# Cross-attention on one core: the start-up with quartered weight loads, the first context chunk turned ahead of the queries, and five filling products

## The edit

The two weights are loaded at the start in pieces of pairs 0-1, 2-3 and 4-7 in place of two halves (0-3, 4-7). A is merged for heads 0 to 3 from the first pieces; the second pieces (`wqT 1`, `wkT 1`) are turned after that, and heads 4 to 7 (`A 2`, `A 3`) are merged only after the first tile's scores. The first context chunk (`ctxT 0`) is turned before the queries of q 0. The filling products at the very start are 5 and not 8. ScalarE reads out `wkT 1`, as well as `wkT 0`.

```diff
-WARM_UP, KEEP_WARM = 8, 3
+WARM_UP, KEEP_WARM = 5, 3
...
-    early_bank = {("wqT", 0): T1_BANK, ("wkT", 0): 2, ("xT", 0): 3, ("A", 0): 0, ("A", 1): T0_BANK, ("A", 2): 4,
-                  ("A", 3): PV_BANK, ("q", 0): 3, ("ctxT", 0): 1, ("ctxT", 1): 2, ("ctxT", 2): T1_BANK,
-                  ("s", 0, 0): T0_BANK, ("s", 0, 1): 1, ("s", 0, 2): 3, ("wqT", 1): 2, ("wkT", 1): T1_BANK}
+    WPAIRS = [range(0, 2), range(2, 4), range(4, 8)]
+    early_bank = {("wqT", 0): T1_BANK, ("wkT", 0): 2, ("xT", 0): 3, ("A", 0): 0, ("A", 1): T0_BANK,
+                  ("wqT", 1): 4, ("wkT", 1): PV_BANK, ("ctxT", 0): 1, ("q", 0): 3, ("ctxT", 1): 2, ("ctxT", 2): T1_BANK,
+                  ("s", 0, 0): T0_BANK, ("s", 0, 1): 1, ("s", 0, 2): 3, ("A", 2): 4, ("A", 3): PV_BANK,
+                  ("wqT", 2): 2, ("wkT", 2): T1_BANK}
...
-    BY_ACT = [("wkT", 0), ("A", 1), ("A", 3), ("A", 5), ("wvT", 0), ("M", 0), ("M", 2)]
+    BY_ACT = [("wkT", 0), ("wkT", 1), ("A", 1), ("A", 3), ("A", 5), ("wvT", 0), ("M", 0), ("M", 2)]
...
+        def pairs_of(e):
+            return range(4 * e[1], 4 * e[1] + 4) if e[0] == "wvT" else WPAIRS[e[1]]
...
         def _(sp):
-            sp.dma_start(w_in[:, 0:WHALF], w_q[:, 0:WHALF]).then_inc(wq_loaded[0], 16)
+            piece = [slice(P * pairs.start, P * pairs.stop) for pairs in WPAIRS]
+            sp.dma_start(w_in[:, piece[0]], w_q[:, piece[0]]).then_inc(wq_loaded[0], 16)
             sp.dma_start(x_in[:, 0, :], x[0]).then_inc(x_first_loaded, 16)
+            sp.dma_start(w_in[:, piece[1]], w_q[:, piece[1]]).then_inc(wq_loaded[1], 16)
+            sp.dma_start(wk_in[:, piece[1]], w_k[:, piece[1]]).then_inc(wk_loaded[1], 16)
             load_rest(sp, 0)
             sp.wait_ge(ctx_loaded, 64)
-            sp.dma_start(w_in[:, WHALF:], w_q[:, WHALF:]).then_inc(wq_loaded[1], 16)
-            sp.dma_start(wk_in[:, WHALF:], w_k[:, WHALF:]).then_inc(wk_loaded[1], 16)
+            sp.dma_start(w_in[:, piece[2]], w_q[:, piece[2]]).then_inc(wq_loaded[2], 16)
+            sp.dma_start(wk_in[:, piece[2]], w_k[:, piece[2]]).then_inc(wk_loaded[2], 16)
...
-            sp.wait_ge(start_filled, filled(("wqT", 1)))
+            sp.wait_ge(start_filled, filled(("wqT", 2)))
...
-                    pe.wait_ge(*copied(("wqT", n // 4)))
-                    pe.wait_ge(*copied(("wkT", n // 4)))
+                    pe.wait_ge(*copied(("wqT", min(n // 2, 2))))
+                    pe.wait_ge(*copied(("wkT", min(n // 2, 2))))
...
         def _(act):
-            act.dma_start(wk_in[:, 0:WHALF], w_k[:, 0:WHALF]).then_inc(wk_loaded[0], 16)
+            first_piece = slice(0, P * WPAIRS[0].stop)
+            act.dma_start(wk_in[:, first_piece], w_k[:, first_piece]).then_inc(wk_loaded[0], 16)
             load_full(act, 0)
```

More of the change, by code:

```diff
@@ L323, in cross_attention @@
         x_first_loaded, x_loaded, wv_loaded = sem("x_first_loaded"), sem("x_loaded"), sem("wv_loaded")
-        wq_loaded = [sem(f"wq_loaded{i}") for i in range(2)]
-        wk_loaded = [sem(f"wk_loaded{i}") for i in range(2)]
+        wq_loaded = [sem(f"wq_loaded{i}") for i in range(len(WPAIRS))]
+        wk_loaded = [sem(f"wk_loaded{i}") for i in range(len(WPAIRS))]
         fc_loaded, rows_loaded, ctx_loaded = sem("fc_loaded"), sem("rows_loaded"), sem("ctx_loaded")
@@ L446, in place @@
                 return (A[:, heads_of(e), :], 1.0 / TEMPERATURE) if kind == "A" else (M[:, heads_of(e), :], 1.0)
-            return (wkT if kind == "wkT" else wT)[:, 4 * n:4 * n + 4, :], 1.0
+            pairs = pairs_of(e)
+            return (wkT if kind == "wkT" else wT)[:, pairs.start:pairs.stop, :], 1.0
+        def pairs_of(e):
+            return range(4 * e[1], 4 * e[1] + 4) if e[0] == "wvT" else WPAIRS[e[1]]
         def by_head(e, src):
-            n = len(range(HEADS)[heads_of(e)]) if e[0] in ("A", "M") else 4
+            n = len(range(HEADS)[heads_of(e)] if e[0] in ("A", "M") else pairs_of(e))
             return src[:, 0:P * n].rearrange("p (h d) -> p h d", h=n)
@@ L772, in project_set, with transpose_w @@
                 pe.matmul(o, A_hi[:, h, :], xT_lo[:, set_rows(i)], start=False, stop=True).then_inc(q_ready, 1)
-            def transpose_w(dst, source, n):
-                for i in range(4):
-                    pair = 4 * n + i
+            def transpose_w(dst, source, pairs):
+                for i, pair in enumerate(pairs):
                     last = pe.transpose(dst[:, P * i:P * i + P], source[:, P * pair:P * pair + P], ident[:, :])
@@ L806, in start @@
                         pe.wait_ge((wq_loaded if kind == "wqT" else wk_loaded)[n], 16)
-                    done = transpose_w(dst, wk_in if kind == "wkT" else w_in, n)
+                    done = transpose_w(dst, wk_in if kind == "wkT" else w_in, pairs_of(e))
                 elif kind == "A":
-                    pe.wait_ge(*copied(("wqT", n // 4)))
-                    pe.wait_ge(*copied(("wkT", n // 4)))
+                    pe.wait_ge(*copied(("wqT", min(n // 2, 2))))
+                    pe.wait_ge(*copied(("wkT", min(n // 2, 2))))
                     done = merge(dst, wkT, e)
```

## What the kernel has to compute

```python
qh = (q @ W_qs).reshape(B, Lq, N_HEAD, K_DIM)          # q: 8 x 100 x 128, W_qs: 128 x 1024
kh = (k @ W_ks).reshape(B, k.shape[1], N_HEAD, K_DIM)  # k = v = context: 8 x 1444 x 128
vh = (v @ W_vs).reshape(B, v.shape[1], N_HEAD, V_DIM)
attn = softmax(einsum('bqhd,bkhd->bhqk', qh, kh) / temperature)
out = einsum('bhqk,bkhd->bqhd', attn, vh).reshape(B, Lq, N_HEAD * V_DIM)
x = out @ fc_w + fc_b + residual
mu, var = mean(x), mean(square(x - mu))
return (x - mu) * rsqrt(var + LN_EPS) * ln_g + ln_b
```

## Baseline

| what | value |
|---|---|
| median of 3 runs | 598.47 us (597.53 to 599.06) |
| the profiled execution's own time | 599.38 us |
| its span in the profile | 597.7 us |
| PE (TensorE matmul) busy | 582.6 us (97%) |
| PEld (TensorE weight load) busy | 522.4 us (87%) |
| DVE (VectorE) busy | 475.3 us (80%) |
| ACT (ScalarE) busy | 410.8 us (69%) |
| POOL (GpSimd) busy | 411.0 us (69%) |
| chain that ended last | PE 73%, DVE 16%, ACT 8%, issue 2% |

### Its profile

The page is one execution under the profiler, slowest core; times in us unless marked ns, Lnnn a source line. Parts: engine busy times, 40 slices in busy tenths (PEclk is TensorE's granted clock), DMA queues, the critical chain, the costliest instruction groups (busy, mean ns, idle before and its releaser), DMA issues.

```text
span 597.7 us, 11008 instructions
## 1 busy us (share of the span) xinstructions
PE 582.6 (97%) x3522; PEld 522.4 (87%) x3522; DVE 475.3 (80%) x1077; ACT 410.8 (69%) x1107; POOL 411.0 (69%) x470
## 2 busy tenths in 40 slices
PE   8999999999999999999999999999999999999996
PEld 7788987898989999898988989888888988888895
DVE  4768978778878689868898688876888688887874
ACT  3767776657877678667777677765786577776771
POOL 5186646966689665876759777786669856687760
PEclk9999999999999999999999999999999999999999
DMA  6124566765646654486533434424333443223241
GB/s 195 36 50 127 133 155 151 190 161 106 140 98 137 175 122 96 98 149 171 139 68 94 118 75 94 93 74 132 95 69 91 96 125 88 62 71 51 57 67 46
DMA packets 154283, 64.20 MB, mean 107 GB/s; under 512 B 137510, under 2 KB 151538, under 8 KB 154226
## 3 DMA queue, kind: packets, MB, share of 16 engines
q1 hardware_dynamic: 153938, 62.51, 45.0%
q10 hardware_dynamic: 288, 0.98, 0.4%
HBM read 27.15 MB, written 11.93 MB: 65 GB/s over the span
## 4 chain that ended last, share of the span: by engine, by line
PE 73%; DVE 16%; ACT 8%; issue 2%; ACTq 0%; DVEq 0%
PE tbank L875 11%; PE pv L956 8%; PE pv L957 8%; PE pv L958 8%; PE ring L743 8%; PE ring L744 7%; PE ring L745 7%; DVE mx L1165 5%; PE ring L967 5%; DVE wt_lo L1341 4%; ACT weights L1021 4%; ACT wt_hi L1131 2%; DVE attended L1216 1%; PE ring L784 1%; PE ring L751 1%
## 5 line engine op out<-in xcount | busy, mean ns | idle before, releaser
L1165 DVE TENSOR_REDUCE mx<-ring 128x1 f32<-128x512 f32 (+2 forms) x309 | 186.9, 633 | 63.6 <-PE ring L745 61.7
L1021 ACT ACTIVATE weights<-ring,neg_max 128x512 f32<-128x512 f32 (+1 forms) x285 | 184.9, 661 | 47.3 <-DVE neg_max L1180 47.1
L1131 ACT ACTIVATE wt_hi<-tbank 128x512 fp32r<-128x512 f32 x195 | 117.1, 600 | 109.3 <-PE tbank L875 73.7
L647 POOL COPY joined<-turned 128x768 uint16<-128x768 uint16 x124 | 127.4, 1061 | 53.3 <-DMA turned<-joined 53.2
L655 POOL TENSOR_TENSOR wt_lo<-joined,wt_hi 128x384 fp32r<-128x384 f32 x124 | 114.3, 943 | 51.6 <-ACT wt_hi L1119 43.5
L1341 DVE TENSOR_TENSOR wt_lo<-tbank,wt_hi 128x512 fp32r<-128x512 f32 (+1 forms) x195 | 122.5, 639 | 27.3 <-ACT wt_hi L1131 27.1
L639 POOL COPY joined<-weights 128x768 uint16<-128x768 uint16 x124 | 100.6, 834 | 44.4 <-ACT weights L1021 38.6
L956 PE MATMUL pv<-wt_hi,ctx_hi 128*128 128x384 f32 (+1 forms) x341 | 124.2, 364 | 1.5 <-DVE attended L1216 1.1
L743 PE MATMUL ring<-ctxT_hi,q_hi 128*128 128x512 f32 (+1 forms) x285 | 121.5, 426 | 1.6 <-ACT weights L1021 1.1
L957 PE MATMUL pv<-wt_hi,ctx_lo 128*128 128x384 f32 (+1 forms) x341 | 117.6, 345 | 0.0
L958 PE MATMUL pv<-wt_lo,ctx_hi 128*128 128x384 f32 (+1 forms) x341 | 117.5, 345 | 0.0
(11 more groups left out here) (157 smaller groups left out, 736.2 us busy)
## 6 DMA issues: line engine op xcount, KB each, us to landing
ctx_in<-in_ctx_dram SPq DMA_DIRECT2D x7, 704.0 KB
recip_rows<-recip_line SPq DMA_DIRECT2D x24, 192.0 KB, 3.9
q_hi<-q_store_hi SPq DMA_DIRECT2D x21, 200.0 KB, 3.1
q_lo<-q_store_lo SPq DMA_DIRECT2D x21, 200.0 KB, 3.2
q_store_hi<-stage SPq DMA_DIRECT2D x16, 200.0 KB, 2.7
q_store_lo<-stage SPq DMA_DIRECT2D x16, 200.0 KB, 3.6
q_store_hi<-stage SPq DMA_DIRECT2D x16, 150.0 KB, 2.7
q_store_lo<-stage SPq DMA_DIRECT2D x16, 150.0 KB, 3.2
```

Source lines behind the costliest of these rows:

```text
L647: pool.tensor_copy(words.rearrange("p (k h) -> p h k", h=2), source[:, :, :].rearrange("p (h s) r -> p h (s r)", h=2)).then_inc(joined_don ...
L1021: done = act.activation(weights[:, t % 2, START[c]:START[c] + WIDTH[c]], src[:, 0:WIDTH[c]], ACT.Exp, bias=neg_max[:, t:t + 1], accum_out= ...
L1131: act.activation(wt_hi[g % 2][:, CS * c:CS * c + CS, at:at + r], tbank[k % TBANKS][:, :, 0:r], ACT.Copy).then_inc(wt_hi_done, 1)
L1165: dve.tensor_reduce(mx[:, t, c:c + 1], src[:, 0:width], AX.X, ALU.max).then_inc(chunk_max, 1)
```

## A guess before measuring

TensorE was taken to bound the whole span, and loads, read-outs and maxima the start. A 1.3 us gain at the first exponentials, mostly given back at q 1, left 0.1 to 0.5 us: 598.1 us, range 596.9 to 599.3.

## Measured

The kernel needs nearly the same time, 0.21% more.

The changed kernel takes 599.63 us (median of 21 runs, 598.40 to 601.94) against 598.47 us: a ratio of 1.0021, with a 95% interval from 1.0013 to 1.0029. It is slower by about 1.2 us. Its runs also lie further apart: the lowest values are 0.9 us apart (598.40 and 597.46), the highest 1.9 us (601.94 and 600.09).

A forecast was written before the change was run, and what follows sets the result against it.

The forecast's parts named there:

- The loads and the first A, about 1 us earlier: Before the first exponential: 256 KB less ahead of the first turned weights saves 0.8 us; first A ready about 1 us earlier.
- The context chunk ahead of the queries, and the maxima at 13.2 us: At the start: chunk waits for the context until about 7.2 us; maxima end at about 13.2 instead of 14.5 us.
- Given back at q 1: After the first exponentials: A 3's read-out stands behind them, so q 1 starts at about 16.0 us, against 16.08 before.
- What should have remained of the change: Over the whole kernel: a gain of 0.1 to 0.5 us of 598 left after the give-back at q 1.
- The rival: At the start: TensorE, idle after five filling products, stays slow several us longer, giving 600.5 us; chance of slower 0.07.

## Looking back

### Why the prediction was wrong

**The main cause.** Five filling products in place of eight leave TensorE idle for about 0.5 us before the first weights land, and in some executions it then keeps its slow pace for 2.8 us longer. In one execution of the changed kernel the filling products went from 421 to about 275 ns for each pass at 4.8 us, in another at 7.6 us, and the second was 0.88 us behind the first at 34 us and at the end. With eight filling products put back and all else of the change kept, the kernel took 598.82 us, 1.0008 of before (interval 0.9999 to 1.0016); unedited, in the same session, it took 599.98 us, 1.0028 (1.0018 to 1.0039). With five filling products as the only edit, the kernel before took 600.88 us, 1.0037 (1.0025 to 1.0049). Fewer filling products mean both less work ahead and an idle time, and no run separates the two fully. One execution speaks for the idle time: with five products and the weights landed by 3.5 us, TensorE was not idle, and the fast pace came at 5.2 us.

**The loads and the first A, about 1 us earlier: right only at times.** The prediction put the loads at 0.8 us and added the three dropped filling products and the narrower read-outs, with the pace left as it was. The loads gave about 0.6 us: the first weights landed at 3.99 us in one execution of the changed kernel and at 4.60 us in one of the kernel before with five filling products. The first turn of weights did start 0.85 us earlier (4.07 against 4.92), the first read-out of A at 6.51 us (7.92 before), and q 0, the queries of heads 0 to 3, at 7.78 us in one execution, as forecast. In the other the read-out of A came at 7.84 and q 0 at 8.67, since the turns, the six filling passes (1.53 instead of 0.85 us) and the merge all ran at the slow pace. This is the step that failed: the products behind the idle time were priced at the durations of the trace before, whose pace those eight filling products had brought about.

**The context chunk ahead of the queries, and the maxima at 13.2 us: right.** The context landed at 7.25 us, the chunk was turned at 7.29, and the maxima ended at 13.08 us in the execution at the fast pace.

**Given back at q 1: right, to a tenth.** q 1, the queries of heads 4 to 7, was put at 16.0 us, held by ScalarE's read-out of A 3 (heads 6 and 7) behind the exponentials; it started at 15.97, after 0.74 us of idle TensorE. With eight filling products and A 3 merged ahead of the scores, q 1 started at 14.89 us, and the kernel took 597.95 us, 0.9990 of before (0.9981 to 0.9999). What should have remained of the change, 0.1 to 0.5 us of gain, was 0.05 us of gain at 34 us in one trace, and 0.06 us of loss with eight filling products, where the median was 1.0008 of before (0.9999 to 1.0016): no gain is left that these runs resolve.

**The rival was the outcome, and was priced and weighed wrongly.** The prediction named this very mechanism, TensorE staying slow behind five filling products, with 600.5 us, and gave slower a chance of 0.07; its sum held nothing for it. The trace before had what it takes to weigh it higher: the fast pace came only at 5.8 us, within the first turns (four passes in 1.07 us, the next four in 0.63), so the filling was cut while the engine had not yet risen. Nor is it all or nothing: it comes in some executions and not in others, and so moved the median by 1.2 us and not by 2. A range that ended at 599.3 left no room for that.

**The clock column does not show it; the clock's own record does.** The two lines are windows of 5 to 6 us of the two executions of the changed kernel (times of PE, PEld, DVE, ACT and POOL with their counts, then the granted clock), the faster one first. The column reads 1.00 in both, with 12 passes against 6:

```profile
5.00:6.00 1.00, 1.00 (x12) 0.88 (x12) 0.44 (x2) 0.38 (x1) 0.00 (x0) 1.00 0.92 325
```

```profile
5.00:6.00 1.00, 1.00 (x6) 1.00 (x6) 0.51 (x2) 0.38 (x1) 0.00 (x0) 1.00 0.88 304
```

Each trace also holds a record of when the clock was granted in full. It starts only some us into the execution, and the column reads 1.00 for the time ahead of it as well. The record starts at 4.83 and 7.62 us in the two executions of the changed kernel, at 5.84 us before, and in each of the eight traces within the first pass that is shorter than the slow ones before it. The spacing of starts, 0.21 against 0.11 us for the same 128-column passes, is the factor of two between the levels of 1.2 and 2.4 GHz. The Trainium skill, "TensorE: Matmul & The Clock Gate", section "What's actually happening", says that "the default state is throttled, and activity releases the throttle"; all the traces here agree, with 421 ns at the opening. Its section "Seeing it yourself" warns that recorded clock events have been observed to be unreliable; in the eight traces here the recorded rise agrees with the durations, and only the column misleads.

**What stays open.** Only the profiled executions show when the pace rose, so how many of the others rose late is inferred from the medians. With two filling products the profiled execution was 2.34 us behind at 34 us, and yet the median was no higher than with five; why is not shown. Past 34 us single executions still drift apart by up to about 1 us, in both directions: the first profile of the changed kernel gained another 1.1 us on that of before by the end. That wasn't traced to a cause. That it comes from collisions of code fetches with the DMA transposes is not borne out: a trace with 7 stalls of the transposes belonged to an execution of 598.18 us, one with 4 to an execution of 599.38 us.

### What to carry to other kernels

Filling products at the start are priced by what they do to the products behind them, not by when the data land: keep TensorE busy until the first real product, and read the pace from the durations and spacing of equal products. Where the runs of a changed kernel spread more than those of before, take a second profile of it before explaining the first. And when work is moved behind a stage on an engine that goes through its list in order, look for who waits for it next: here one read-out of 0.39 us, behind ScalarE's exponentials, gave back a gain of 1.4 us.

### What was not expected of the hardware

An idle time of 0.5 us, far shorter than the 2.5 us of work ahead of it, was followed by the rise of TensorE's pace at 4.8 us in one execution and at 7.6 us in another of the same program. With idle times of 1.1 and 2.0 us the rise came at 9.5 and 10.5 us in the profiled executions. With none it came at 4.8 us in both kernels with quarters and eight filling products, at 5.2 us with quarters and five, and at 5.8 us in the kernel before. These are single executions, one or two for each kernel.

A column of the granted clock that reads 1.00 is no proof of the fast pace at a start: it did so over passes of 421 ns, and the record that it is drawn from began only at the rise.
